# The floor on the decay factors of a state-space layer, made by GpSimd instead of VectorE

## The edit

GpSimd makes the floor on `da`, once for each state, as soon as ScalarE's two exponentials of that state are done, and signals it by a new semaphore `da_ready`. In the first group it follows the add of y of the state before; in the others it stands ahead of GpSimd's own piece of the step (`norm` or `ffn_tile`), or, for the later states of an attention step, ahead of that state's add. VectorE's program for a state loses the operation and waits for `da_ready` ahead of the scan. ScalarE's wait for a free buffer still counts the scan, now as the third mark of the state.

```diff
@@ -60,7 +60,7 @@
 SP_M, SP_DT, SP_N = 1, 12, 13
 SMALL = 1 / 64
 SPLIT_N = 4
-UNIT_N = 4
+UNIT_N = 3
 TAIL_YT, TAIL_X1, TAIL_N = 2, 4, 4
 KV_N = 5
 PROD_N = 2 * QT
@@ -102,7 +102,7 @@
           "tensor": dict.fromkeys(["pe_hu", "pe_ctx", "pe_sc", "pe_w2", "pe_qp", "pe_at", "pe_comb",
                                    "pe_qb"], 1),
           "scalar": dict.fromkeys(["act_g", "act_hq"], 1),
-          "gpsimd": dict.fromkeys(["pool_at", "pool_act", "kv", "y_add"], 1),
+          "gpsimd": dict.fromkeys(["pool_at", "pool_act", "kv", "y_add", "da_ready"], 1),
           "vector": dict.fromkeys(["x2_ready", "ffn", "unit", "tail", "hc"], 1)}
 CREDIT_OF = {name: c for names in CREDIT.values() for name, c in names.items()}
 
@@ -278,7 +278,7 @@
             fold_hi pe_fold fold_lo w13_hi pe_w13 w13_lo st_w_0 st_w_1 st_w_2 st_w13_0 st_w13_1 ld_w_0 ld_w_1 ld_w_2
             mem_set a_ready conv_scaled ln1 ln2 ln3 pow1 pow2 pow3
             pe_x1t act_conv_in conv act_tanh xc_ready pe_proj act_dt_raw act_bc_hi act_bc_part bc_split
-            pe_z act_z softplus act_e act_ln pe_b pe_c act_da unit hc y_tail y_add
+            pe_z act_z softplus act_e act_ln pe_b pe_c act_da da_ready unit hc y_tail y_add
             tail pe_yt pe_x2t act_hq
             kv pe_kv act_kb pe_qb prod_done pe_qp act_qp pe_sc softmax act_ex pool_at pe_at act_at pe_ctx
             act_ctx pe_wo x2_ready pe_x3t act_x3t pe_logit act_ge gate pe_comb act_comb pe_hu pe_g act_tf
@@ -468,11 +468,17 @@
                 for rows, cols in ((slice(0, SEQ), slice(0, DC)), (slice(SEQ, P), slice(DC, P))):
                     kv.link(nc.gpsimd.tensor_tensor(bd[rows, :, cols], kr[rows], kr_t[rows], ALU.add))
 
+            def floor_da(g, n):
+
+                pool.wait_ge(*s.at("act_da", (g * NS + n + 1) * KD))
+                d3 = da[:, n % 2].rearrange("p k (b t) -> p (k b) t", b=NB)[:, :, 1:]
+                nc.gpsimd.tensor_scalar(d3, d3, LOG_FLOOR, None, ALU.max).then_inc(s["da_ready"], 1)
+
             def unit(g, n):
 
                 last = n - 2
                 if 1 <= last <= Y_N:
-                    pool.wait_ge(*s.at("unit", (g * NS + n - 1) * UNIT_N + 4))
+                    pool.wait_ge(*s.at("unit", (g * NS + n - 1) * UNIT_N + 3))
                     pool.wait_ge(*s.at("hc", g * NS + last + 1))
                     pool.wait_ge(*s.at("y_add", g * Y_N + last - 1))
                     nc.gpsimd.tensor_tensor(y[:, :, :], y[:, :, :], h[:, last % SLOTS],
@@ -495,24 +501,36 @@
             rstd(0, 0)
             pool.wait_ge(*s.at("ld_const", 80))
             rope_keys(0)
+            floor_da(0, 0)
             for n in range(NS):
                 unit(0, n)
+                if n + 1 < NS:
+                    floor_da(0, n + 1)
             rstd(1, 0)
             rstd(0, 1)
 
             def body(g, ahead, further):
                 for p in range(HP):
+                    now = states(p, ahead)
+                    for n in now[:1]:
+                        floor_da(g + 1, n)
                     norm(g, p)
-                    for n in states(p, ahead):
+                    for n in now:
+                        if n != now[0]:
+                            floor_da(g + 1, n)
                         unit(g + 1, n)
                 rstd(2, g)
                 for n in states(HP, ahead):
+                    floor_da(g + 1, n)
                     unit(g + 1, n)
                 if ahead:
                     rope_keys(g + 1)
                 for m in range(MT):
+                    now = states(HP + 1 + m, ahead)
+                    for n in now:
+                        floor_da(g + 1, n)
                     ffn_tile(g, m)
-                    for n in states(HP + 1 + m, ahead):
+                    for n in now:
                         unit(g + 1, n)
                 if ahead:
                     rstd(1, g + 1)
@@ -878,12 +896,10 @@
                 steps.mark(V.tensor_tensor(v[:, :, :], u[:, :, :], b, ALU.mult))
                 if n:
                     times_c(g, n - 1)
-                dve.wait_ge(*s.at("act_da", (g * NS + n + 1) * KD))
-                d3 = da[:, n % 2].rearrange("p k (b t) -> p (k b) t", b=NB)[:, :, 1:]
-                steps.mark(V.tensor_scalar(d3, d3, LOG_FLOOR, None, ALU.max))
                 dve.wait_ge(*steps.at(1))
                 steps.mark(V.tensor_scalar(v[:, :, :], v[:, :, :], LOG_FLOOR, None, ALU.max))
-                dve.wait_ge(*steps.at(3))
+                dve.wait_ge(*steps.at(2))
+                dve.wait_ge(*s.at("da_ready", g * NS + n + 1))
                 if n > SLOTS:
                     dve.wait_ge(*s.at("y_add", g * Y_N + n - SLOTS))
                 elif n == SLOTS:
```

## The program it belongs to

```python
dt = softplus(dt_raw @ dt_proj_w.T + dt_proj_b)
A = -exp(A_log)                                   # 256 channels x 16 states
log_dA = maximum(dt[..., None] * A, LOG_EPS)      # LOG_EPS = log(1e-38)
dBx = dt[..., None] * B_ssm[:, :, None, :] * xc[..., None]
log_dBx = log(maximum(dBx, 1e-38))
a_star = cumsum(log_dA, axis=1)
h = exp(a_star + cumlogsumexp(log_dBx - a_star, axis=1))
y = einsum('bts,btds->btd', C_ssm, h) + D_param * xc
```

## Baseline

| | |
|---|---|
| time before, median of 3 (lowest to highest) | 1159.57 us (1158.35 to 1160.46) |
| profiled execution | 1157.58 us, span 1155.7 us |
| busy: TensorE / VectorE / ScalarE / GpSimd | 909.8 / 842.8 / 368.6 / 302.2 us |
| share of the chain that ended last: VectorE / TensorE | 43% / 41% |
| floor on da, VectorE, x64: shortest / median / longest | 672 / 679 / 1853 ns |
| floor on v, VectorE, x64: the same | 679 / 686 / 1786 ns |
| scan, VectorE, x64: the same | 2291 / 2292 / 4311 ns |
| add of y, GpSimd, x52: mean | 2620 ns |

### Its profile

How to read it: one execution, slowest core, us unless ns; L and a number is a source line. 1 busy time by engine, 2 the same in 40 slices (tenths; PEclk the granted TensorE clock), 3 DMA queues, 4 the chain that set the end, 5 groups by cost and what they waited for, 6 DMA issues and landing times.

```text
span 1155.7 us, 12431 instructions
## 1 busy us (share of the span) xinstructions
PE 909.8 (79%) x4387; PEld 639.7 (55%) x4387; DVE 842.8 (73%) x1199; ACT 368.6 (32%) x1039; POOL 302.2 (26%) x184
## 2 busy tenths in 40 slices
PE   2263769889777778998867778997866698999898
PEld 1151555555455556565555556665654465667776
DVE  4899986477687888589979888589979885341531
ACT  1453424445312321453403221445303221343121
POOL 4024310011333651011333740010335640110031
PEclk9775569889787889999868889999958799999899
DMA  7039001432212214211002314121002223210151
GB/s 236 28 137 327 1 19 55 137 132 83 81 43 74 91 55 149 84 56 55 1 1 82 105 37 155 56 73 37 1 4 92 91 76 110 80 55 28 37 173 51
DMA packets 43997, 92.02 MB, mean 80 GB/s; under 512 B 8032, under 2 KB 19552, under 8 KB 43328
## 3 DMA queue, kind: packets, MB, share of 16 engines
q1 hardware_dynamic: 43936, 91.23, 23.8%
HBM read 76.02 MB, written 15.20 MB: 79 GB/s over the span
## 4 chain that ended last, share of the span: by engine, by line
DVE 43%; PE 41%; issue 7%; ACT 6%; POOL 1%; DMA 1%; SPq 0%; DVEq 0%; ACTq 0%; POOLq 0%
PE bank L1100 17%; DVE h L891 11%; PE bank L1206 9%; DVE v L878 5%; PE bank L1238 3%; DVE da L883 3%; DVE v L885 3%; PE bank L1325 3%; DVE region L942 3%; DVE h L870 3%; PE bank L1219 2%; DVE region L969 2%; PE bank L1249 1%; DVE region L970 1%; PE bank L1358 1%
## 5 line engine op out<-in xcount | busy, mean ns | idle before, releaser
L1100 PE MATMUL bank<-x_hi,w_hl 128*128 128x512 f32 x752 | 279.7, 434 | 42.2 <-DVE region L969 41.1
L1100 PEld LDWEIGHTS bank<-x_hi,w_hl 128*128 128x128 f32 x752 | 152.3, 203 | 90.6 <-issue 56.9
L478 POOL TENSOR_TENSOR y<-y,h 128x1024 f32<-128x1024 f32 x52 | 136.3, 2620 | 112.8 <-DVE h L891 112.8
L891 DVE TENSOR_TENSOR_SCAN h<-da,v 128x1024 f32<-128x1024 f32 x64 | 158.5, 2477 | 2.2
L1100 PE MATMUL bank<-x_lo,w_hl 128*128 128x512 f32 x376 | 155.6, 414 | 0.0
L530 ACT ACTIVATE region<-bank 128x512 f32<-128x512 f32 x148 | 88.0, 598 | 206.4 <-PE bank L1206 102.2
L486 POOL TENSOR_TENSOR region<-region,sm_s 128x512 f32<-128x512 f32 x32 | 39.6, 1238 | 408.8 <-DVE sm_s L960 408.8
L1206 PE MATMUL bank<-region,n_mat 128*64 128x512 f32 x512 | 127.8, 645 | 14.7 <-DVE region L942 14.7
L492 POOL TENSOR_TENSOR region<-region 128x512 f32<-128x512 f32 x52 | 86.6, 1665 | 194.8 <-ACT region L530 158.5
L942 DVE TENSOR_TENSOR region<-bank,rope_q 128x512 f32<-128x512 f32 x192 | 121.9, 685 | 21.4 <-PE bank L1100 19.5
L1100 PE MATMUL bank<-bc_parts,sel_bc 96*128 96x512 bf16 x128 | 48.9, 465 | 63.8 <-DVE h L870 59.3
(11 more groups left out here) (159 smaller groups left out, 1335.0 us busy)
## 6 DMA issues: line engine op xcount, KB each, us to landing
w_hl<-w_split SPq DMA_DIRECT2D x52, 512.0 KB, 3.9
w_hl<-w_split SPq DMA_DIRECT2D x32, 768.0 KB, 4.4
w_split<-w_hl SPq DMA_DIRECT2D x13, 512.0 KB, 3.3
w<-in_w SPq DMA_DIRECT2D x52, 128.0 KB, 2.6
w_split<-w_hl SPq DMA_DIRECT2D x8, 768.0 KB, 3.3
w<-in_w SPq DMA_DIRECT2D x13, 256.0 KB, 3.6
x_raw<-in_x SPq DMA_DIRECT2D x4, 512.0 KB, 4.7
region<-in_wq SPq DMA_DIRECT2D x1, 2048.0 KB, 11.5
```

Source lines behind the costliest of these rows:

```text
L478: nc.gpsimd.tensor_tensor(y[:, :, :], y[:, :, :], h[:, last % SLOTS], ALU.add).then_inc(s["y_add"], 1)
L891: steps.link(V.tensor_tensor_scan(h[:, n % SLOTS].rearrange("p k t -> p (k t)"), da[:, n % 2].rearrange("p k t -> p (k t)"), v[:, :, :].re ...
L1100: last = mm(b, l, r, start=i_ == 0, stop=i_ == len(pairs) - 1)
```

## Timing with the edit

Run time went up by 5.7%.

The kernel takes 1224.6 us after the change (median; lowest 1224.31, highest 1225.35) against 1158.96 us before: a ratio of 1.057, 95% interval 1.055 to 1.059. It is 66 us slower. The profiled execution took 1224.72 us, its span is 1222.8 us.

The account below looks back on a forecast made before the run. VectorE was taken to bound the first sixteen states; some 45 states losing 0.5 us each (+22 us) and 12 gaining 0.6 us each (-7 us) gave about +15 us: 1175 us, range 1150 to 1195.

Parts of the forecast that it names:

- the floor on GpSimd was taken at 1.2 us: GpSimd's new floor of 1008 columns: estimated 1.2 us, between 0.9 us from its memset and 2.37 us from its two-source add.
- the two engines shut each other out: First sixteen states: GpSimd's floor runs into VectorE's floor on v or scan, so a state grows 0.5 us to 6.4 us.
- VectorE is relieved of its 0.68 us a state: First sixteen states, bounded by VectorE: the change takes the 0.68 us floor on da out of a 5.91 us state.
- The rest of the sum: All 64 states: some 45 with an add of y give +22 us, 12 without give -7 us, together about +15 us.
- the formula: One steady state of the first sixteen: 5.91 - 0.68 + 1.2 = 6.4 us, 0.5 us more.
- The add of y is over when the floor starts: First sixteen states before the change: GpSimd's 2.37 us add lies beside two PSUM-reading products and ends when VectorE's floor starts.
- The rival, that GpSimd's idle time hides the floor: GpSimd's floor falls where VectorE waits or reads PSUM: about 1135 us; any gain over 0.2% was given 0.17.
- Most states are alike: Same 0.5 us loss taken for most states: 52 of 64 have an add of y, some 45 on the path, +22 us.

## Looking back

### Why the prediction had the direction right and the size wrong

The forecast was 1175 us, range 1150 to 1195; the kernel took 1224.6 us, a loss of 66 us and not of 15. Two steps failed: the floor on GpSimd was taken at 1.2 us and lasts 2.73 us, and what was said to decide, that the two engines shut each other out, costs less than VectorE's relief brings as long as VectorE doesn't wait for the floor.

**The main cause** is that VectorE's scan now waits for a GpSimd floor of 2.73 us, which starts only when ScalarE's exponentials and GpSimd's earlier work are done and, where a scan is running, gets through only behind that scan. When GpSimd made the same floor at the same place in its order, but of another tile, and the scan waited for the exponentials alone, the kernel took 1148.7 us. When the scan waited for three memsets of nearly the same length instead (2.97 us), which read nothing, it took 1222.4 us. Taking the wait away brings it from 1224.6 to 1148.7; taking the floor's reading away brings almost nothing. The first group of tokens alone shows the same: its last scan ended at 139.50 us without any floor on `da`, at 153.11 with the floor that nobody reads, at 179.10 after the change and at 177.33 with the memsets.

The loss splits into three parts, by the ratios to the kernel before, each of 1160 us:

| step | ratio | part |
|---|---|---|
| no floor on either engine | 0.9605 | -46 us: VectorE's relief |
| GpSimd makes a floor that nobody waits for | 0.987 | +31 us: competition for the on-chip memory that both engines read (SBUF) and for GpSimd's time |
| the scan waits for it (the change) | 1.057 | +81 us: the wait, and what comes of it |

By the intervals of the ratios the last two parts are certain to some 6 to 8 us each.

Point by point:

- *VectorE is relieved of its 0.68 us a state.* Right, and worth more than the floor's 3% of the chain: without the floor on either engine the kernel took 1118.1 us, and a regular state of the first group fell from 5.91 to 5.32 us.
- *A floor on GpSimd takes 1.2 us, between 0.9 us (from a memset) and 2.37 us (from a two-source add).* This is the first step that failed. It took 2.73 us, above what had been called the upper bound; the operation with two sources was no bound for the one with a scalar. With the floor cut to 441 columns, so that it took 1.32 us, the kernel took 1164.5 us, 0.2% slower than before. So the size of this term carries most of the missing loss, and that the direction came out right was in part luck: a floor of about the assumed length would have changed next to nothing. The rest of the sum is too dear, though: with 2.73 us it gives about 1245 us where 1224.6 were measured, with 1.32 us about 1181 where 1164.5 were.
- *What decides is that the two engines shut each other out, so a state grows by what the floor exceeds VectorE's.* This is the second step that failed. They do shut each other out, but by this a floor that nobody reads should have cost as much, some 1245 us, and the kernel with it took 1148.7. By the formula a state would have been 5.91 - 0.68 + 2.73 = 7.96 us; the regular ones took 7.41 after the change and 6.02 with the floor unread. Scans are shut out by the add of y: one issued at 109.46 ended 2.14 us behind the add that ended at 111.62. A scan under way holds off the floor: one issued during a scan lasted 4.70 us and ended 2.53 us behind it, and six of the 64 were held off in this way. The floor holds off a scan only early on: a scan issued 1.6 us after the floor's start took its usual 2.29 us, those issued 0.15 to 0.18 us after it 0.7 us more. In the regular states after the change this and the wait work together: floor, add and scan follow one another in 2.53 + 2.74 + 2.14 = 7.41 us, though ScalarE is early. With the scan waiting for memsets instead, which a scan doesn't hold off, such states took 5.3 to 7.1 us, while those where ScalarE is late rose to 10 or 11.
- *The add of y is over when the floor starts.* Not quite: its row ends at 102.22, and VectorE's floor started at 102.08. That floor took its usual 0.68 us all the same, and nothing of the sum hangs on it.
- *What the forecast didn't have: the wait.* It set GpSimd's work against VectorE's as a sum of occupied time, and left out that GpSimd's result is now a link in the chain. Before the change the exponentials that ended at 133.66 were floored at 133.69, in 0.69 us. After it, exponentials that ended at 146.86 gave a floor at 149.67, then an add, then a scan that ended at 154.12; GpSimd itself had stood idle for 3.60 us before. The scan released at the end of that floor ran into the add that had just begun, and took 4.37 us instead of 2.29. The floors waited 194.1 us for ScalarE in all, while GpSimd was busy 42% of the time: idle time that lies ahead of the input can't be used.
- *The rival, that GpSimd's idle time hides the floor (about 1135 us).* The kernel with the floor that nobody reads shows it in part, at 1148.7 us: GpSimd's idle time hides the floor as work, but not as a wait.
- *Most states are alike, with 45 of the 64 on the path at the same price.* They weren't alike. The first group of tokens, with 16 of the 64 states, lost 28.9 us; the second 3.0, the third 16.8 and the fourth 17.0.

In the rows of VectorE the account is close. After the change scans and the waits before them take 208.5 + 52.9 = 261.4 us, against 158.5 + 2.2 and the floor's 50.6 + 6.5, together 217.8, before. That is 43.6 us more; the floor on `v` adds 13.1 us (60.2 against 47.1). These 56.7 us are the greater part of the 66. That a scan released late also finds another GpSimd operation running is part of it: the scans' mean rose from 2.48 to 3.26 us. Holding GpSimd's add of y back until one scan later brought the mean to 2.71 us but the waits before the scans to 81.5 us, and the time only to 1215.5 us. How the 81 us divide between waiting for the floor and being shut out behind it stays open. TensorE's mean granted clock was also lower in the profiled execution, 0.851 against 0.866, and TensorE was busy for 8.8 us more (918.6 against 909.8); by an estimate from these rows the clock added about that much at most, and no run separates it.

### What to carry to other kernels

Before moving an operation to an idle engine, find when its input is ready and when its result is wanted: here 0.68 us right between two VectorE operations became 2.73 us in another engine's order, and a relief worth 46 us was paid for with 112 us. Price the operation by the same operation on that engine, or treat the size as unknown and give the range for it; a copy of the operation that nobody waits for, beside one that is waited for, tells in two runs what the operation costs as work and what it costs as a wait.

### What the runs showed of the hardware that was not expected

GpSimd's maximum with a scalar, float32, takes longer than its addition of two tensors: 2.77 us for 1024 columns against 2.35 to 2.37 us undisturbed, and 1.32 us for 441 columns. The two lengths give (2.77 - 1.32) / 583 = 2.5 ns a column. The Trainium skill ("GPSIMD Engine Reference", section 3.1) puts a loop body of at most two operations at 1.03 cycles an element and the two-input add at about 2.6, at 1.2 GHz; estimates from these figures are 0.9 us for a floor of 1008 columns and 2.2 us for the add of 1024. The add agrees roughly (2.37 us here), the floor doesn't (2.73 us), and the measurement decides.

A GpSimd floor holds VectorE off at its start and again near its end, and not between. Timelines after the change, in the expert block, three floors with the floor on `v` beside each:

```profile
699.87 2.73 POOL L475 TENSOR_SCALAR da<-da 128x1008 f32<-128x1008 f32 x1
...
700.77 0.69 DVE L900 TENSOR_SCALAR v<-v 128x1024 f32<-128x1024 f32 x1
...
708.14 3.05 POOL L475 TENSOR_SCALAR da<-da 128x1008 f32<-128x1008 f32 x1
...
709.62 0.68 DVE L900 TENSOR_SCALAR v<-v 128x1024 f32<-128x1024 f32 x1
```

```profile
660.61 2.73 POOL L475 TENSOR_SCALAR da<-da 128x1008 f32<-128x1008 f32 x1 [0.31 <-ACT da L590]
...
662.94 0.95 DVE L900 TENSOR_SCALAR v<-v 128x1024 f32<-128x1024 f32 x1
```

The floor on `v` issued 0.90 us after GpSimd's began took its usual 0.69 us, inside GpSimd's operation. Issued 0.17 us after, in the run whose GpSimd floor nobody reads, it took 1.39 us, so it got through some 0.9 us after GpSimd's start. Issued 1.48 us after, it took its usual time and GpSimd's floor lasted 3.05 us instead of 2.73. Issued 2.33 us after, it took 0.26 us longer. A scan issued 1.6 us after GpSimd's floor began was not held, and that floor took 2.71 us. The Trainium skill ("SBUF — State Buffer", section "SBUF: two separate sides") says of the shared port pair that whoever starts first "gets the pair for the whole instruction"; that agrees with scans beside the add of y, which end 2.14 us behind it, and not with these rows. The same section counts an operation with two SBUF inputs as blocked only by a GpSimd operation that reads SBUF; where the scan waited for three memsets instead of the floor the rows agree, with a scan of 2.29 us issued at 111.26 inside the next state's memsets, from 109.73 to 113.13:

```profile
109.73 3.40 POOL L478 MEMSET other<- 128x1024 f32 x3
111.26 2.29 DVE L910 TENSOR_TENSOR_SCAN h<-da,v 128x1024 f32<-128x1024 f32 x1
```
